# The second read-out's query spread on VectorE, a sigmoid by hyperbolic tangent, and a new order of turns

### What does this kernel compute?

```python
Q = (X @ q1_w.T).reshape(b, l, H, d)
K = (X @ k1_w.T).reshape(b, l, H, d)
W = K[..., :, None] * V[..., None, :]
...
Wc = jnp.cumsum(W * R / Gc, axis=1) * Gc
O1 = jnp.einsum('blhd,blhde->blhe', Q, Wc)
E = V[:, 1:] - O1[:, :-1]
Qm = Q[:, :-1] * (-1.0 / sqd)
Qm = -jnp.where(Qm >= 0, Qm, 0.02 * Qm)
K2 = X[:, :-1] @ k2_w.T
K2 = jax.nn.sigmoid(K2 / math.sqrt(dim) * 0.02).reshape(b, l - 1, H, d)
W2 = jnp.cumsum(K2[..., :, None] * E[..., None, :], axis=1)
O2 = jnp.einsum('blhd,blhde->blhe', Qm, W2)
out = (O1.reshape(b, l, dim) + O2.reshape(b, l, dim)) @ c_proj_w.T
...
for l in range(DEPTH):      # 2 layers: shift, qkv, l2norm, rotary, local attention of window 128, gated MLP with GELU
    x = _layer(x, wqkv[l], q_scale[l], k_scale[l], wo[l], ln_g[l], ln_b[l], w1[l], b1[l], w2[l], b2[l])
```

### Which lines change?

The spread of the masked queries (`bd2`) is done on VectorE, after its copy of the first state's increment, and no longer on GpSimd. The second keys' sigmoid is 0.5 (1 + tanh(z/2)): a hyperbolic tangent on ScalarE and one operation of VectorE. `PERIOD` and `BEGIN` hold a new order of turns on every engine.

```diff
@@ ACT_STEPS, DVE_STEPS, POOL_STEPS
-DVE_STEPS = ["ln0_stats", "ln0_agg", "ln0_eps", "X", "Qm", "bd1", "K2T_1", "K2T",
+DVE_STEPS = ["ln0_stats", "ln0_agg", "ln0_eps", "X", "Qm", "bd1", "K2T",
...
-             "Lmin", "Lclip", "Gc", "rGc", "u", "O1", "dS1", "En",
+             "Lmin", "Lclip", "Gc", "rGc", "u", "O1", "dS1", "bd2", "En",
...
@@ PERIOD (the orders of sp, pool, act and dve are replaced in the same way)
-    "pe": "DBAADBCACABCADBBDCADBDCADCADBCABBADBCCACCDCABCACADCDDABAADCBCDCDBBDABBDDBACBDCABCDBADACCDAAB"
-          "CCBBDCACADADBDDBDBDCADBBDCAABBCCACDABBDCADACBDCADABCCBDDBABBADBCDACBDAABCAABDAACCDDACBCDDBCD"
-          "ABCABCAABDABBDDACDBBCBCCCDCA",
+    "pe": "ABCABBDBBACDBACCCADDCADADDDCDBCBBCAACDACCBDCABCACADCDDABAACBCCBBADBDABBDCCBDDDADBCDAABDCCDCAB"
+          "CABBCDCADDCDBDABDBDADCDCABCBABBADAACBACBDABCADCABDDCCDDBBADBDACBDACBAACBAABBADCADCADDCCDBDAB"
+          "ACCBAABBDCDBBADBBDACBCCCADCA",
@@ BEGIN
-    "sp": {"A": (3, 1), "B": (0, 1), "C": (2, 1), "D": (2, 1)},
-    "pool": {"A": (3, 1), "B": (23, 0), "C": (24, 0), "D": (4, 1)},
-    "act": {"A": (1, 1), "B": (35, 0), "C": (38, 0), "D": (7, 1)},
-    "pe": {"A": (1, 1), "B": (47, 0), "C": (0, 1), "D": (5, 1)},
+    "sp": {"A": (2, 1), "B": (1, 1), "C": (2, 1), "D": (2, 1)},
+    "pool": {"A": (2, 1), "B": (22, 0), "C": (0, 1), "D": (4, 1)},
+    "act": {"A": (2, 1), "B": (35, 0), "C": (38, 0), "D": (6, 1)},
+    "pe": {"A": (2, 1), "B": (47, 0), "C": (52, 0), "D": (5, 1)},
     "dve": {"A": (2, 1), "B": (58, 0), "C": (60, 0), "D": (8, 1)},
@@ GpSimd, stage o1
-                    pool.wait_ge(pe_done[u], at(pe_done, u, "o1"))
-                    for t in range(LT):
-                        ins = g.tensor_tensor(head_blocks(u, t), QmT[u][:, t:t + 1, 0:P].to_broadcast([P, LPH, P]),
-                                              head4[:, :, None].to_broadcast([P, LPH, P]), ALU.mult)
-                    ins.then_inc(*I(u, "bd2"))
-                    yield
@@ ScalarE, stage kT
-                    A(K2T[u], S[:, D:2 * D].rearrange("p (t n) -> p t n", t=LT), ACT.Exp,
-                      scale=-0.02 / D ** 0.5).then_inc(*I(u, "K2T"))
+                    A(K2T[u], S[:, D:2 * D].rearrange("p (t n) -> p t n", t=LT), ACT.Tanh,
+                      scale=0.01 / D ** 0.5).then_inc(*I(u, "K2T"))
@@ TensorE, stage s2a
-                    pe.wait_ge(pool_done[u], at(pool_done, u, "bd2"))
+                    pe.wait_ge(dve_done[u], at(dve_done, u, "bd2"))
@@ VectorE, stage kT
-            def sigmoid_of_exp(u, t, step):
-                v.tensor_scalar(t, t, 1.0, None, ALU.add).then_inc(*I(u, step + "_1"))
-                dve.wait_ge(dve_done[u], at(dve_done, u, step + "_1"))
-                v.reciprocal(t, t).then_inc(*I(u, step))
...
-                    sigmoid_of_exp(u, K2Tf[u], "K2T")
+                    v.tensor_scalar(K2Tf[u], K2Tf[u], 1.0, 0.5, ALU.add, ALU.mult).then_inc(*I(u, "K2T"))
@@ VectorE, stage o1
                     own_heads(u, 1)
+                    for t in range(LT):
+                        ins = v.tensor_tensor(head_blocks(u, t), QmT[u][:, t:t + 1, 0:P].to_broadcast([P, LPH, P]),
+                                              head4[:, :, None].to_broadcast([P, LPH, P]), ALU.mult)
+                    ins.then_inc(*I(u, "bd2"))
                     yield
```

More of the change, by code:

```diff
@@ L64 @@
              "lnf_stats", "lnf_agg", "lnf_eps", "lnf", "out"]
-POOL_STEPS = ["XT_halo", "ln0_rstd", "gdot", "XT_keep", "O1_halo", "gcb", "Vu", "acc", "bd2", "O1_keep", "E1", "S1", "E2", "S2",
+POOL_STEPS = ["XT_halo", "ln0_rstd", "gdot", "XT_keep", "O1_halo", "gcb", "Vu", "acc", "O1_keep", "E1", "S1", "E2", "S2",
               "lnc_rstd", "lnz_rstd",
@@ L78 @@
 PERIOD = {
[L79 to L83, removed]
-    "pe": "DBAADBCACABCADBBDCADBDCADCADBCABBADBCCACCDCABCACADCDDABAADCBCDCDBBDABBDDBACBDCABCDBADACCDAAB"
-          "CCBBDCACADADBDDBDBDCADBBDCAABBCCACDABBDCADACBDCADABCCBDDBABBADBCDACBDAABCAABDAACCDDACBCDDBCD"
-          "ABCABCAABDABBDDACDBBCBCCCDCA",
-    "dve": "DCCDCCCAACDAAACDAACBACBDACDDCACBBCBBBDBCACAADCBBBDBCCDBCADCACDDAACDCABACACABCDDDDCDBABAADDAB"
-          "ADDCBBCCBCDCBAABCCDDABBACBCDBBABCDCCAADDBBACBBBADDBBADABBCCCDBDBBDDDACABDDCADDCBBBDAAAAACCDD"
-          "BCBCACABDAACDCACADADCBBBABCBADCCDABABDBBCDDDDCDABACBBDDCDDABADAAABCDACBB",
+    "sp": "BADDDCCDCACAAABBBBDDDAADDAACCCBABCDCABBBC",
+    "pool": "CDACBCCABABDBACDDCDABADCCDDAABCDCAAACBDACCABBCDBBBBBCADBBDDDCACAACADBCBAADBCBADBBADCDDDDABCA"
+          "CAADBC",
+    "act": "AABADBBACDCACCCBCDAACDCBCBBCBABCBDDBDAAACBCCBDABDCDDDDDCAAACDCCAACBBCBDCDADABDBCDBBDBBACADAB"
+          "BCDADCADADDBCCBDADBCAAAAABCCBABDACCCDDCBAABCBDBDBBBADDDBDCCCAADA",
+    "pe": "ABCABBDBBACDBACCCADDCADADDCDBCBBCAACDACCBDCABCACADCDDABAACBCCBBADBDABBDCCBDDDADBCDAABDCCDCAB"
+          "CABBCDCADDCDBDABDBDADCDCABCBABBADAACBACBDABCADCABDDCCDDBBADBDACBDACBAACBAABBADCADCADDCCDBDAB"
+          "ACCBAABBDCDBBADBBDACBCCCADCA",
+    "dve": "DAACCACCCABACDBADADBBABBBCCBACCADCDCDCDCACACDABBCBCDDCADCADCDBAADCCBABACABACCDCDDBDBAAADABAC"
+          "CBCBCDBDCBDDAABCDCDDAABBCCBDBBCBADAACCDDBCBBBBDDCBABDCBBACAADDDBDDBBACAACBDDBBCDBDDAAAADDACC"
+          "CCCBDABAACACBADCAADDCBABBBCADBDAACDCDBDDDBBBDCABCBBCADCBAAABAADACDDDBCBD",
 }
 BEGIN = {
[4 rows of a table removed]
[4 rows of a table added]
     "dve": {"A": (2, 1), "B": (58, 0), "C": (60, 0), "D": (8, 1)},
```

### Where does the old version spend its time?

How to read it: one execution, slowest core, us unless ns; L and a number is a source line. 1 busy time by engine, 2 the same in 40 slices (tenths; PEclk the granted TensorE clock), 3 DMA queues, 4 the chain that set the end, 5 groups by cost and what they waited for, 6 DMA issues and landing times.

```text
span 1935.3 us, 40692 instructions
## 1 busy us (share of the span) xinstructions
PE 1849.8 (96%) x14976; PEld 1405.8 (73%) x14976; DVE 1569.2 (81%) x4819; ACT 1068.5 (55%) x2572; POOL 715.2 (37%) x1073
## 2 busy tenths in 40 slices
PE   6999999999999999999999999999999999999998
PEld 4568865878758787587875878658786687866877
DVE  7977899668996789967899678996789867899675
ACT  3356655565465654656545565455654556546563
POOL 3633255322552225422254222542226422264221
PEclk8999999999999999999999999999999999999999
DMA  7010100101000010010100101001010010100101
GB/s 232 2 38 24 56 20 2 38 25 57 18 12 31 21 57 18 12 38 17 55 18 13 37 28 50 12 14 37 28 54 7 14 36 28 54 7 14 36 27 36
DMA packets 60341, 64.02 MB, mean 33 GB/s; under 512 B 17116, under 2 KB 42224, under 8 KB 60144
## 3 DMA queue, kind: packets, MB, share of 16 engines
q1 hardware_dynamic: 55536, 57.24, 8.9%
q10 hardware_dynamic: 4608, 4.20, 0.6%
HBM read 19.43 MB, written 4.19 MB: 12 GB/s over the span
## 4 chain that ended last, share of the span: by engine, by line
PE 60%; DVE 25%; issue 9%; POOL 4%; ACT 2%; DMA 0%; SPq 0%; POOLq 0%; DVEq 0%; ACTq 0%
PE psum L938 11%; PE psum L849 7%; PE psum L950 6%; PE psum L907 5%; PE psum L916 5%; PE psum L890 5%; PE psum L839 4%; DVE big L993 4%; PE psum L872 4%; PE psum L696 3%; DVE V L1005 2%; PE psum L856 2%; PE psum L823 1%; PE psum L897 1%; POOL zz L526 1%
## 5 line engine op out<-in xcount | busy, mean ns | idle before, releaser
L409 POOL TENSOR_TENSOR rstd<-ve,mhalf 128x1 f32<-128x1 f32 x192 | 106.3, 554 | 739.6 <-DVE ve L1207 482.6
L938 PE MATMUL psum<-hT,w 128*128 128x128 f32 x2560 | 325.3, 277 | 3.7 <-DVE big L1224 2.8
L938 PEld LDWEIGHTS psum<-hT,w 128*128 128x128 f32 x2560 | 304.4, 191 | 23.2 <-issue 15.6
L557 ACT ACTIVATE big<-big,gr 128x256 f32<-128x256 f32 (+1 forms) x512 | 294.3, 579 | 25.0 <-DVE gr L1171 23.8
L526 POOL TENSOR_TENSOR zz<-zz,mhalf 128x16 f32<-128x16 f32 x64 | 186.4, 2913 | 144.9 <-DVE zz L1125 144.9
L849 PE MATMUL psum<-wqkv,hT 128*128 128x512 f32 x512 | 231.5, 595 | 0.0
L557 ACT ACT_TABLE_LOAD x172 | 220.7, 1283 | 3.8 <-PEq L1254 0.8
L557 ACT ACTIVATE big<-psum 128x512 f32<-128x512 f32 (+2 forms) x192 | 135.7, 720 | 139.6 <-PE psum L849 134.3
L1165 DVE CUSTOM_DVE_ANT_0 big<-psum,band 128x256 f32<-128x256 f32 (+1 forms) x512 | 186.9, 402 | 28.2 <-issue 26.7
L557 ACT ACTIVATE hT<-psum 128x256 f32<-128x256 f32 x128 | 49.0, 383 | 240.3 <-PE psum L830 131.7
L950 PE MATMUL psum<-w,big 128*128 128x256 f32 x768 | 178.2, 382 | 3.5 <-DVE big L1224 3.1
(11 more groups left out here) (143 smaller groups left out, 3702.2 us busy)
## 6 DMA issues: line engine op xcount, KB each, us to landing
K<-K SPq DMA_DIRECT2D x64, 256.0 KB, 2.4
V<-V SPq DMA_DIRECT2D x64, 256.0 KB, 2.5
K<-x SPq DMA_DIRECT2D x32, 128.0 KB, 2.3
x<-x SPq DMA_DIRECT2D x32, 128.0 KB, 2.3
out<-V ACTq DMA_DIRECT2D x32, 128.0 KB, 1.8
w<-w SPq DMA_DIRECT2D x6, 640.0 KB
hT<-X SPq DMA_DIRECT2D x64, 56.0 KB, 1.9
wqkv<-wqkv SPq DMA_DIRECT2D x2, 1536.0 KB
```

The costliest lines, as they stand in the source:

```text
L409: g.tensor_tensor(rstd[u][:, :], ve[u][:, :], mhalf[:, 0:1], ALU.pow).then_inc(*I(u, name))
L557: return nc.scalar.activation(out_, in_, func, **kw)
L938: ins = mm(S[:, c + n * P:c + (n + 1) * P], w1_s[l][:, k, o + j * P:o + (j + 1) * P], hT[u][:, k, 1:P + 1], start=k == 0, stop=k == KD - 1)
```

### What were the times without the change?

| | |
|---|---|
| time, median of 3 runs | 1938.15 us (1937.24 to 1939.44) |
| the profiled execution: its time, its span | 1937.04 us, 1935.3 us |
| TensorE busy | 1849.8 us, 96% |
| TensorE weight load busy | 1405.8 us, 73% |
| VectorE busy | 1569.2 us, 81% |
| ScalarE busy | 1068.5 us, 55% |
| GpSimd busy | 715.2 us, 37% |
| chain that ended last | PE 60%, DVE 25%, issue 9%, POOL 4%, ACT 2% |

### Did it help?

Change in run time: +0.31%.

The changed kernel takes 1943.3 us (median of 6 runs, 1942.19 to 1947.24) against 1937.99 us (6 runs) before: a ratio of 1.0031, with a 95% interval of 1.0019 to 1.0042. It is slower by 5.3 us. The time lies just inside the range of 1914 to 1944 us, but on the other side of the kernel before than the prediction put it.

The account below looks back on a forecast made before the run. The prediction took TensorE to bound the kernel, put the swapped VectorE operations at nothing, and took 8 us of TensorE idle time off 1937.99 us through the new order: 1930 us, range 1914 to 1944.

Parts of the forecast that it names:

- the two operations were put at nothing: On VectorE, reciprocal of the second keys loses 56.1 us, spread adds 53 us; net 3 us less, nothing to speak of.
- The gain from the new order: Spread fills a VectorE gap ahead of the scores; 1.1 us off TensorE's 7.5 idle us per 240, 8 us over seven stretches.
- The strongest way to the other side: VectorE, 94% busy: 32 spreads each delay a mask or product 0.4 us; TensorE stands 13 us longer, 1951 us; slower 0.19.
- TensorE bounds the kernel: In the steady part TensorE is busy 232.46 of 240 us, leaving 7.5 us idle.
- the spread's own time on VectorE: The spread's 64 operations on VectorE cost 0.83 us each, 53 us.
- The table loads: ScalarE reloads tables 172 times at 1.28 us; sharing with GELU removes some 32, with neither adds as many; mostly hidden in slack.
- the better case: On ScalarE, the hyperbolic tangent shares a table with the GELU turns, so some 32 loads (41 us) go.

### Why was the prediction wrong?

**The main cause.** Moving the spread to VectorE, together with the orders made for it, costs more than the tangent gives. The tangent alone, in the old orders, took 1923.1 us, 15.0 less than the kernel before. From there the times are these, each with the tangent (a period is the time between two output stores of one thread):

| | spread on GpSimd | spread on VectorE |
|---|---|---|
| old orders | 1923.1 us, period 238.6 us | 1954.4 us, period 242.1 us |
| new orders | 1943.6 us, period 241.1 us | 1943.3 us, period 241.2 us |

The changed kernel is the last of them. In the old orders the spread on VectorE costs 31.3 us. The new orders take 11.1 us of that back, and 20.2 us stay: −15.0 and +20.2 make the 5.3 us of the result, within rounding. Neither half of the pair has a price of its own. The new orders gain 11.1 us where VectorE has the spread and lose 20.5 us where GpSimd has it, and in them the spread's place is worth 0.3 us, inside the scatter. With the spread on GpSimd the new orders need four more turns of GpSimd, which were placed by hand. What the tangent is worth in the new orders was not measured.

**Where in the trace.** TensorE idles 7.54 us in 240 in the kernel before, 5.97 with the tangent alone, 8.49 with the tangent, the new orders and the spread on GpSimd, and 8.66 in the changed kernel. In the old orders it waits for VectorE. Before, that was 19.7 us at the transposes of the first read-out, 14.6 at the masks and 10.5 at `En`, the difference of the values and the first read-out that VectorE makes for the second read-out's scores; with the spread on VectorE in the old orders the last wait is 20.1 us. The changed kernel waits for ScalarE, 17.3 us at the attention scores, 9.8 at the transposes of the probabilities, 9.0 at the scores of the read-outs, and 7.9 and 5.5 us for GpSimd. All but the 9.0 are the same within 0.2 us with the spread on either engine, so they come with the orders. They are not a matter of ScalarE's load alone: in the 20 us in which TensorE idled most, 3.69 us, ScalarE was busy 8.00. Which single turns cost it is not settled. With two of TensorE's turns moved out of the waits for the keys, a period at full clock got only 0.2 us shorter, since the wait for the exponentials behind them grew from 1.04 to 1.91 us.

**The step that failed: the two operations were put at nothing.** The prediction set the reciprocal (56 us away) against the spread (53 us more), found "3 us less, nothing to speak of", and gave the pair no term in its sum. As VectorE's time this was near, but it does not say who waits. With both operations and the old orders the kernel took 1954.4 us, 16.4 more than before. The tangent gave 15.0 us, and the spread beside it cost 31.3 us, 0.98 us for each of the 32 spreads; with the reciprocals kept it cost 51 us. It stands ahead of `En`, for which TensorE already waited 10.5 us in the kernel before, a row that the prediction did not use. A blank reduction of 1.34 us that nothing reads, put in the spread's place with the real one still on GpSimd, cost 43.5 us, with 20.6 us of waits for `En`. So the price is VectorE's time ahead of `En` and the masks, and not a spread that comes later.

**The gain from the new order.** The prediction took 1.1 us off TensorE's 7.5 idle us in 240, 8 us in all, because "the order is made anew for that". No row stood behind this size, and the stretch that it read, 1000 to 1020 us with 1.6 idle us, was not the worst: from 1040 to 1060 us TensorE idled 2.06 us. Against the old orders with both operations, the new ones gave 11.1 us, so a gain of that kind was there; that it is near 8 us is luck. It was subtracted from the kernel before, which does not carry the 16.4 us. Against that kernel 1.1 us of idle time were added, not taken off.

**The strongest way to the other side.** The prediction named one: each spread could hold a mask or a product of VectorE back by 0.4 us, 13 us in all. That is the right kind of price, and in the old orders it was 0.98 us. In the changed kernel the loss has another form: the waits for masks are down to 5.1 us, and the largest waits are for ScalarE.

**What held.** TensorE bounds the kernel: it is busy 95% of the span. The reciprocals went, and the spread's own time on VectorE was even less than said, 0.68 us an operation and 41 us in all where 53 were predicted. The table loads went from 172 to 151, 21 fewer, where 32 were said for the better case, but not by the tangent alone: with it in the old orders they stayed at 172.

### What carries over to other kernels?

Two sums that cancel on one engine do not cancel in time: price each operation where it stands in that engine's order, look for waits that already stand behind that place, and try the halves of a change apart. Here half of the change, without the new order, was 1% faster than the whole. An order of turns belongs to one set of operations and durations, so a new one is a change of its own: the same orders gained 11.1 us with one set and lost 20.5 us with another. With rows of the old order alone, the sign of a new one is open, since the waits that it removes can come back at another engine, as here for ScalarE.

### What did the runs show of the hardware?

**The same VectorE operation has two durations.** In the kernel before, the first read-out's spread (128x512, two inputs in SBUF) took 0.68 us in 49 of 64 cases and 1.30 us in the other 15. In all 15 a wide multiplication of GpSimd (128x256 or 128x512) had begun 0.18 to 0.26 us earlier and still ran. In eight of the short cases one began 0.12 us after VectorE's operation, which took 0.70 us. Timelines of the kernel before, VectorE and GpSimd:

```profile
946.01 2.13 DVE L1024 TENSOR_TENSOR big<-qT,head 128x512 f32<-128x512 f32 x2
```

```profile
945.76 1.23 POOL L531 TENSOR_TENSOR qT<-gr,ones 128x512 f32<-128x512 f32 x1
```

The pair takes 2.13 us, the first of it 1.53 us, since GpSimd's operation holds until 946.99 us. In the changed kernel none of the 128 such operations is long (the longest took 0.71 us), and the scaling of the layer norms of the two layers (128x128) had 16 long ones instead of 33 of 128. These two groups take 9.4 and 10.6 us less, and the spread 12 us less than predicted; that makes up the fall of VectorE's total by 35 us where 3 were predicted. The Trainium skill (SBUF — State Buffer, section SBUF: two separate sides) says that such a pair shares a port of SBUF which the one that starts first holds for its whole instruction while the other blocks; the trace agrees for these multiplications. It does not show it for GpSimd's power: in the changed kernel 16 such operations of VectorE ran wholly inside a power of 128x16 that took 2.9 us, and took 0.68 us all the same.

**A gap of TensorE can cost twice.** With the two turns moved, the gap of 1.91 us was followed by a fall of the granted clock from 2.4 to 1.2 GHz in five of eight periods, 1.5 us each time. The profiled execution of the changed kernel, with gaps up to 1.2 us at that place, keeps 2.4 GHz through the steady part. The length of the gap alone does not decide. With both operations in the old orders TensorE had seven gaps of 2.46 us, and the clock fell behind one of them; with the spread on VectorE and the reciprocals kept, it fell behind all seven gaps of 1.65 us.
